# A transformer layer on eight cores: order of the first stage, ends of the attention blocks, moments of the output tiles, and buffers for W1

## The edit

In the first stage, items of the first chunk are ordered R, R, V, V instead of R, V, R, V; the moments, deviations and transposes of the second and third chunks move within the list; the value bias and the tokens from 1024 on are loaded after the first key and query weights have landed; the first load of q is listed after chunk 2 instead of chunk 6. For blocks that are not the last of their queries, the denominators' DMA comes two steps earlier and the other events two to five steps later. The third norm's moments of an output tile become an event of their own. The third and fourth W1 tiles behind attention get buffers of their own in k_fm, loaded when the last score is done.

```diff
@@ projection_items
             loads.append((g, vv, c))
+            values = []
             for sec in range(2):
                 if sec == 0 or c < 4:
                     items.append(("R", ld, len(its)))
                     its.append((sec, g, c))
                 if vv is not None:
-                    items.append(("V", ld, 2 * sec))
+                    values.append(("V", ld, 2 * sec))
+                    if ld:
+                        items.append(values.pop())
+            items += values
...
-END_LAGS = [(8, 14, 15, 19, 29, 31), (8, 11, 12, 15, 22, 24)]
+END_LAGS = [(6, 18, 19, 24, 31, 33), (8, 11, 12, 15, 22, 24)]
...
+OUTSIDE = [x[2] for x in ITEMS[INSIDE:REST]]
+W1_BUF = [2 + OUTSIDE.index(f) - 2 if f in OUTSIDE[2:4] else f % 2 for f in range(48)]
+W1_BEFORE = [max((x for x in range(f) if W1_BUF[x] == W1_BUF[f]), default=None)
+             for f in range(48)]
+W1_TURN = [W1_BUF[:f + 1].count(W1_BUF[f]) for f in range(48)]
@@ schedule
         halves = [(i, y) for i in own for y in range(2)]
+        moment = {-1: ((0, 1), (2, 3), (), ()), 0: ((), (), (0, 1), (2, 3))}.get(
+            c, ((0, 1), (2, 3), (), ()))
+        turned = ((), (0,), (1, 2), (3,)) if c == 0 else ((0,), (1,), (2,), (3,))
         for j in range(4):
             if c + 2 < 8:
-                ev += [("M", 4 * (c + 2) + u, 0) for u in ((0, 1), (2, 3), (), ())[j]]
-                if j == 3:
+                ev += [("M", 4 * (c + 2) + u, 0) for u in moment[j]]
+                if j == 3 and c > 0 or c == -2 and j == 3:
                     ev.append(("R", c + 2, 1))
             part = halves[len(halves) * j // 4:len(halves) * (j + 1) // 4]
+            turns = [("T", 4 * (c + 1) + u, 0) for u in turned[j]] if 0 <= c + 1 < 8 else []
             for n, (i, y) in enumerate(part):
-                if n == 1 and 0 <= c + 1 < 8:
-                    ev.append(("T", 4 * (c + 1) + j, 0))
+                if n == 1 and c != 0:
+                    ev += turns
...
-            if len(part) < 2 and 0 <= c + 1 < 8:
-                ev.append(("T", 4 * (c + 1) + j, 0))
+            if len(part) < 2 or c == 0:
+                ev += turns
             ev += [("D", it, 0) for it, at in moved if at == 4 * c + j]
-            if j == 2 and c + 2 < 8:
+            if j == 2 and c + 2 < 8 and not -1 <= c <= 0:
                 ev.append(("R", c + 2, 0))
         if 0 <= c + 1 < 8:
             ev.append(("W", c + 1, 0))
-        if c == 6:
+        if -1 <= c <= 0:
+            ev += [("R", c + 2, 0), ("R", c + 2, 1)]
+        if c == 2:
             ev.append(("Q", 0, 0))
...
-            for kind, n in (("X", -22), ("XA", -14), ("AT", -11), ("L1", 7), ("R2", 8),
-                            ("L2", 9), ("R3", 12), ("X1", 14), ("L3", 14)):
+            for kind, n in (("X", -22), ("XA", -14), ("AT", -11), ("L1", 7), ("R2", 9),
+                            ("L2", 9), ("M3", 12), ("R3", 14), ("L3", 15), ("X1", 17)):
...
-            then.setdefault(first + 6, []).append(("WL", x + 2, 0))
+            if x + 2 < 48 and x + 2 not in OUTSIDE[2:]:
+                then.setdefault(first + 6, []).append(("WL", x + 2, 0))
...
-        then.setdefault(NSTEP + 8 + 4 * x, []).extend([("I", i, 9), ("WL", f + 2, 0)])
+        then.setdefault(NSTEP + 8 + 4 * x, []).extend(
+            [("I", i, 9)] + [("WL", f + 4, 0)] * (f + 4 in OUTSIDE))
...
+    then.setdefault(NSTEP, []).extend([("WL", f, 0) for f in OUTSIDE[2:4]])
@@ w1_at
+            if f in OUTSIDE[2:4]:
+                b = 7 * S + (W1_BUF[f] - 2) * 2048
+                return k_fm[:, b:b + 2048]
@@ sync engine
-            for src, dst in [(bkq_d, bkq_t), (b1pt_d, b1_pt), (bvb_d, bvb_t)]:
+            for src, dst in [(bkq_d, bkq_t), (b1pt_d, b1_pt)]:
                 sync.dma_start(dst[:, :], src).then_inc(sb.h("P0d"), 16)
             for t in range(4, 8):
                 load_x(t)
             load_angles(0)
+            sync.wait_ge(sb.h("wk0"), 16)
+            sync.dma_start(bvb_t[:, :], bvb_d).then_inc(sb.h("P0d"), 16)
             for t in range(8, 12):
                 load_x(t)
...
-                    if i >= 2:
-                        sync.wait_ge(sb.h("item"), F_ITEM[i - 2] + 1)
+                    if W1_BEFORE[i] is not None:
+                        sync.wait_ge(sb.h("item"), F_ITEM[W1_BEFORE[i]] + 1)
+                    if i in OUTSIDE[2:4]:
+                        sync.wait_ge(sb.h("scr"), NSTEP)
                     load_w1(sync, i)
@@ vector engine, norm_2
                 vector.scalar_tensor_tensor(
                     x, a, rs2[:, u:u + 1], x, ALU.mult, ALU.add).then_inc(sb.h("xs"), 1)
+
+            def moments_3(u):
                 vector.wait_ge(sb.h("xs"), u + 1)
-                moments(x, bn3, mv3, u, "b3", "mv3")
+                moments(x_t[turn(u)[0]], bn3, mv3, u, "b3", "mv3")
```

More of the change, by code:

```diff
@@ L522, in load_w1 @@
                 w1b_s[:, (f % 16) * 2048:(f % 16) * 2048 + 2048],
-            ).then_inc(sb.h("wl%d" % (f % 2)), 16)
+            ).then_inc(sb.h("wl%d" % W1_BUF[f]), 16)
         @blk.gpsimd
@@ L915, in _ @@
                         elif what == "F":
-                            tensor.wait_ge(sb.h("wl%d" % (arg % 2)), 16 * (arg // 2 + 1))
+                            tensor.wait_ge(sb.h("wl%d" % W1_BUF[arg]), 16 * W1_TURN[arg])
                         elif ld < 8:
@@ L1289, in _ @@
                     norm_2(i)
+                if kind == "M3":
+                    moments_3(i)
                 if kind == "L3":
@@ L1441, in _ @@
                 norm_2(u)
+                moments_3(u)
             for u in range(12, NTO):
```

## What the kernel has to compute

```python
x = x + attn_ref(_layernorm(x), Wqkv, bqkv, Wo, bo, gamma, beta)
x = x + ffn_ref(_layernorm(x), w1, b1, w2, b2)

def attn_ref(x, ...):
    q, k, v = split(x @ Wqkv + bqkv)           # 16 heads of 64
    q, k = rope(q), rope(k)
    w = softmax(q k^T / sqrt(64))
    h = x + (w v) @ Wo + bo
    return layernorm(h) * gamma + beta

def ffn_ref(x, w1, b1, w2, b2):                # 1024 -> 4096 -> 1024
    return gelu(x @ w1 + b1) @ w2 + b2
```

## Baseline

| | |
|---|---|
| time, median of 3 runs | 1718.99 us (1682.03 to 1891.7) |
| time of the profiled execution | 1681.61 us |
| its span on the slowest core | 1680.0 us |
| cores' spans | 1663.6 to 1680.0 us |
| TensorE busy | 1560.5 us (93%) |
| ScalarE busy | 1266.4 us (75%) |
| VectorE busy | 650.3 us (39%) |
| first score matmul of attention | at 162.16 us |
| first GELU behind attention | at 1341.05 us |

### Its profile

The page is one execution under the profiler, slowest core; times in us unless marked ns, Lnnn a source line. Parts: engine busy times, 40 slices in busy tenths (PEclk is TensorE's granted clock), DMA queues, the critical chain, the costliest instruction groups (busy, mean ns, idle before and its releaser), DMA issues.

```text
span 1680.0 us, 35900 instructions; the slowest of 8 cores (1663.6 to 1680.0 us)
## 1 busy us (share of the span) xinstructions
PE 1560.5 (93%) x11876; PEld 782.3 (47%) x11876; DVE 650.3 (39%) x913; ACT 1266.4 (75%) x1288; POOL 432.1 (26%) x420
## 2 busy tenths in 40 slices
PE   2998999799999999878999998999999978999997
PEld 1443555355555554333445544555455433444443
DVE  3895576344443675000632453222731213410001
ACT  3563999699999999999999988999999923340210
POOL 0654334243311333003302321002424021032101
PEclk9999999999999999999999999999999989999999
DMA  9978655879723343324357753445476487593512
GB/s 231 301 204 199 181 152 146 142 122 152 139 88 97 104 139 104 94 55 101 88 143 178 182 155 123 130 144 171 147 211 214 142 273 238 179 298 124 163 38 75
DMA packets 140556, 259.10 MB, mean 154 GB/s; under 512 B 41824, under 2 KB 84960, under 8 KB 136288
## 3 DMA queue, kind: packets, MB, share of 16 engines
q1 hardware_dynamic: 97472, 168.70, 33.4%
q0 software_dynamic: 42912, 88.09, 23.3%
HBM read 214.52 MB, written 77.73 MB: 174 GB/s over the span
## 4 chain that ended last, share of the span: by engine, by line
PE 67%; ACT 12%; DMA 9%; issue 5%; DVE 5%; SPq 1%; ACTq 0%; POOL 0%; DVEq 0%; POOLq 0%
PE ps L1026 22%; PE ps L959 20%; PE ps L999 10%; ACT ring L1177 10%; PE ps L1052 7%; PE ps L1096 3%; DMA wbuf<-wv 2%; DMA k_fm<-pre_s 2%; DMA csn<-pre_s 2%; PE ps L949 2%; DMA wbuf<-w1b_s 1%; PE ps L943 1%; DMA qao<-q_s 1%; DMA den<-pvcb 1%; SPq L777 1%
## 5 line engine op out<-in xcount | busy, mean ns | idle before, releaser
L1177 ACT ACTIVATE ring<-ps,negB_t 128x1024 bf16<-128x1024 f32 x1024 | 1096.2, 1116 | 79.4 <-PE ps L999 62.4
L1026 PE MATMUL ps<-ring,v_tm 64*65 64x512 bf16 x4096 | 624.1, 379 | 1.1 <-ACT ring L1177 0.5
L999 PE MATMUL ps<-qao,k_fm 64*128 64x512 bf16 x2048 | 413.5, 379 | 44.2 <-ACT ring L1177 40.9
L1026 PEld LDWEIGHTS ps<-ring,v_tm 64*65 64x65 bf16 x4096 | 245.4, 107 | 220.6 <-issue 93.7
L999 PEld LDWEIGHTS ps<-qao,k_fm 64*128 64x128 bf16 x2048 | 125.2, 94 | 177.0 <-issue 109.9
L959 PE MATMUL ps<-k_fm,wbuf 64*128 64x512 bf16 x1376 | 197.9, 378 | 0.0
L1334 DVE COPY csn<-ps 128x1024 f32<-128x1024 f32 x48 | 58.8, 1224 | 266.0 <-PE ps L959 246.8
L650 POOL TENSOR_TENSOR sq_t<-stg 128x512 bf16<-128x512 bf16 x48 | 56.7, 1182 | 241.4 <-DVE stg L1240 238.3
L959 PEld LDWEIGHTS ps<-k_fm,wbuf 64*128 64x128 bf16 x1376 | 80.3, 94 | 68.3 <-issue 33.7
L1432 DVE TENSOR_TENSOR pvcb<-ps,pvcb 128x1024 f32<-128x1024 f32 x8 | 9.8, 1222 | 212.6 <-PE ps L1052 191.8
L1225 DVE TENSOR_SCALAR rope_t<-ps,bkq_s 128x512 f32<-128x512 f32 x36 | 27.2, 755 | 137.6 <-PE ps L959 137.6
(11 more groups left out here) (166 smaller groups left out, 1795.3 us busy)
## 6 DMA issues: line engine op xcount, KB each, us to landing
wbuf<-w1b_s SPq DMA_DIRECT2D x56, 512.0 KB, 5.3
pre_s<-csn SPq DMA_DIRECT2D x48, 512.0 KB, 5.3
lnT<-ln_s POOLq DMA_DIRECT2D x20, 1024.0 KB, 6.6
k_fm<-pre_s SPq DMA_DIRECT2D x27, 512.0 KB, 6.7
k_fm<-x SPq DMA_DIRECT2D x24, 512.0 KB, 10.5
csn<-pre_s SPq DMA_DIRECT2D x21, 512.0 KB, 7.1
csn<-csk SPq DMA_DIRECT2D x32, 256.0 KB, 3.8
csn<-snk SPq DMA_DIRECT2D x32, 256.0 KB, 4.4
```

The source lines that it names most:

```text
L999: last = tensor.matmul(ps[:, b:b + 512], k_fm[half, p * S + kc * 128:p * S + kc * 128 + 128], q_t[half, (j % 2) * 512:(j % 2) * 512 + 512] ...
L1026: last = tensor.matmul(pv_b[hh][0:65, :], v_tm[half, v0:v0 + 65], ring[half, r0:r0 + 512], start=(kc == 0 and k == 0), stop=(kc == KC - 1 ...
L1177: scalar.activation(ring[:, (n % RING) * 1024:(n % RING) * 1024 + 1024], ps[:, b:b + 1024], AF.Exp, bias=negB_t[:, p:p + 1], scale=0.125). ...
```

## Forecast, written ahead of the run

The prediction took TensorE's late first rotation and then VectorE to limit the first stage, ScalarE's exponentials to pace attention, and W1 loads the part behind; 9 + 6 + 10 = 25 us off 1681.6 gave 1657 us, range 1638 to 1686.

## On the chip

The kernel needs nearly the same time, 0.42% less.

The time of the changed kernel stands to that of the kernel before as 0.9958, with a 95% interval of 0.9943 to 0.9973: about 7 us less of 1681.6 us (5 to 10 us by the interval), where 25 us were forecast.

The account below looks back on a forecast made before the run.

Parts of the forecast that it names:

- The start: First stage: second rotation ahead of the value weights and q loaded early, together 9 us saved.
- one rotation with VectorE's work: First stage: VectorE-bound stretch ahead by one rotation, its two 1.89 us matmul halves and VectorE work behind, about 7 us.
- The 2.36 us that the first score waited for the load of q: End of first stage: the early load of q takes this wait away, counted within the start's 9 us.
- Attention: Inside attention: a later reciprocal cuts VectorE's 19.3 us of waits for denominators, saving 6 us; the rest is hidden.
- Behind attention: Behind attention: two more buffers let two W1 loads run ahead, saving 10 of 13.67 us.
- Its price, 13.67 us: Behind attention: two W1 loads of 6.39 and 7.28 us on the chain, of which 10 us were counted.
- The split moments: Third norm's moments of an output tile as an event of their own: counted as nothing.
- The other side: Held-back loads starve the first stage, later block ends delay VectorE's copies: about 1720 us; slower by over 2%, chance 0.06.

## Afterwards

### Why the prediction was wrong

The kernel became about 7 us faster, ratio 0.9958 (0.9943 to 0.9973), where 25 us were forecast: 9 at the start, 6 in attention and 10 behind it. The main cause of the gain is the two buffers for W1 tiles behind attention: put into the kernel before by themselves, they gave 0.9974 (0.9964 to 0.9984), about 4 us. The other two terms of the sum, 15 of the 25 us, show in no stage of the traces, and the third came out at 4 us. The 2.7 us between the two ratios lie within what the timing leaves open.

**The start: 9 us forecast, nothing measured.** The prediction took TensorE's late first rotation for the thing that holds the first stage, and counted one rotation with VectorE's work, 7 us, as won. The first rotation did start at 28.7 in place of 37.2 us. But the first value product waits for its weights, and it started at 43.7 us as a mean of the cores in both kernels: their load is issued at 2.6 us and takes 41 to 42 us, with the DMA engines 99 to 100% busy from 40 to 50 us. TensorE came to the second 512 tokens no sooner (56.6 us, 55.5 before). The row with that wait, 0.70 us, was among those that the prediction rested on; the failed step is that this small number was read as the size of the limit, so that all that TensorE did sooner was counted as won. It is only what is left of a wait when something else is nearly as late: with both rotations out of the way it became 6.11 us. Work moved ahead of it fills a gap and leaves the end of the gap where it is. Part of the time was lost to the clock too: half idle between 40 and 50 us, TensorE was granted 0.66 of its clock there on five cores and 0.83 on three, and 16 matmuls of the first value product took 4.96 in place of 3.62 us on core 5.

With the first value items run without this wait, on weights that had landed, the clock stayed at its upper level, the second 512 tokens began 7.6 us sooner (49.0 us), and the first exponential came 3 to 4 us sooner, at 158.1 us against 161.2 and 162.4 us in two kernels whose first stage is that of the change. With only the transposes of the second 512 tokens moved ahead of these items, those tokens began 4.4 us sooner, and neither the first exponential (161.3 us) nor the time moved by more than equal kernels differ. So the landing holds back about half of what was counted, and a second loss stands behind it. The prediction took VectorE for the limit there (57.23 of 60 us busy from 60 to 120 us), but TensorE was busy 59.78 of the same 60 us; what exactly takes the rest isn't shown.

The 2.36 us that the first score waited for the load of q were read rightly and did go, to 0.20 us. It bought nothing: the first exponential came 117.9 us behind the first value product before and 118.7 us after (means of the cores).

**Attention: 6 us forecast, none measured.** The prediction said that a later reciprocal stops VectorE from waiting for denominators. The link that it read from the rows was there: on core 3 VectorE's 11.1 us wait ended at 302.0 us, TensorE's 7.9 us behind it at 304.0 us, and ScalarE's 9.1 us behind that at 306.5 us. And VectorE's wait did stop: 12.5 us per core between 160 and 460 us fell to 2.0 us. The failed step is the saving of 6 us from the reciprocal alone, as the chain goes on. Behind the reciprocal stand a store to DRAM and a broadcast load, and the multiply that needs them is in VectorE's order too. The reciprocal and the store moved by four steps and the broadcast by five, but the multiply by only two, and so the wait for the broadcast grew from 2.8 to 14.4 us per core. TensorE's waits for the value copies queued behind it did not fall: 4.1 us before, 6.5 us now, and 4.4 to 7.5 us in all kernels with the new lags. Nor did ScalarE, whose exponentials were taken to set the pace, stand idle less in attention (47.2 us per core before, 48.4 us now). With the new lags alone in the kernel before, the two waits were 2.2 and 14.1 us and attention took 1174.7 us against 1172.3 us before.

**Behind attention: 10 us forecast, 4 us measured.** The mechanism was right: the two loads of W1 went off the chain, and the five tiles took 17.2 in place of 23.9 us. The term was mis-sized twice. Its price, 13.67 us, was the length of two loads on the chain that ended last, but part of a load runs beside matmuls: on that core TensorE waited 3.15, 1.81 and 2.06 us for W1 tiles, 7.0 us in all, and the stage gave 6.7 us as a mean of the cores. Then the prediction, which knew that the tiles go through DRAM (one store and one load each), took off 3.67 us for it without asking when the last one comes. The second product needs 32 GELU pieces, and the last of them ended 58.4 us after attention before, and 54.3 us after it now: a gain of 4.1 us, which is what the stage gave (W1 tiles and second product together 60.2 and 56.2 us). Neither other buffers for two of these tiles (54.6 us) nor holding back 2 MB of other loads (54.9 us) moved it, though the latter brought the middle piece 5.9 us sooner. The traffic as a whole would explain this, 14 MB a core at 265 GB/s in that stretch; that the order of each tile's store and load sets the end instead isn't ruled out, as no run took bytes away.

The Trainium skill, page "Perfetto Trace Analysis", section "Roofline", gives 358 GB/s as a core's share of the memory when both cores of a pair use it, and about 435 GB/s as what its 16 DMA engines can move. The mean of this stretch is below both, and the busiest fortieth of 1341 to 1396 us on core 5 moves 420 GB/s, between the two; no run here shows that either of them binds.

**The split moments**, counted as nothing, show nothing in any stage. **The other side** that was named, a first stage starved by the loads held back (the value bias and the tokens from 1024 on), did not come: VectorE waited for the value bias on six of the eight cores (5.97 us on core 5), but on the two that did not wait the first exponential came 118.4 and 118.7 us behind the first value product, as on the others (118.5 to 119.4 us).

### What to carry to other kernels

A short wait at the end of a chain is not the size of its cause: ask when the thing waited for arrives, not how long the wait is, and expect work that is moved ahead of it to turn into a longer wait. Nor is the length of a transfer on the chain the price of the transfer: the engine's own wait for it is. When one step of a chain of small transfers is put later to spare an engine's queue, look at every later step of the chain that stands in the same queue. Where data makes a round trip through DRAM, the time at which its last piece lands is the number to forecast; faster production ahead of it is worth only what moves that time.

### What was not expected of the hardware

Doing work sooner made TensorE slower. In the changed kernel it finished the products of both rotations at 38.4 us on core 5, had little to do until 44.9 us, and was granted 0.66 of its clock from 40 to 50 us, with 16 matmuls at 4.96 us in place of 3.62 us; on the other cores it was 0.66 or 0.83. In the kernel before, busy until just ahead of the same landing, it was granted 1.00 on all cores, and so it was in the changed kernel with the first value items on weights that had landed. With the second chunk's transposes moved ahead of the value items the clock of that stretch was 0.69 on core 5, and 32 matmuls took 9.97 us. The Trainium skill, page "TensorE: Matmul & The Clock Gate", section "What's actually happening", says that the clock is gated between 1.2 and 2.4 GHz by how busy the array has been; these rows agree, with a stretch of 0.66 lying partly at either level.

A store of 4 KB took longer than a broadcast load of 256 KB. On core 5 of the changed kernel the reciprocals' store to DRAM took 10.1 us between 295 and 320 us, and the broadcast behind it 5.6 us; in a quieter stretch from 700 to 740 us the store took 3.4 us. The DMA engines moved 149 and 77 GB/s in these stretches, at busy shares of 1.02 and 0.32. The Trainium skill, page "Perfetto Trace Analysis", section "DMA Instruction — HWDGE (DVE, Sync)", says that the semaphore of a transfer waits until its write is confirmed, and that this can take long when the target is DRAM. Both durations run from issue to landing, and so would hold that; whether the write or the queue ahead of it took the other 6.7 us was not tried.
